# A transformer block on one core: bias kept on chip, later loads, and the query lows of one group on VectorE

**Trace summary.** The page is one execution under the profiler, slowest core; times in us unless marked ns, Lnnn a source line. Parts: engine busy times, 40 slices in busy tenths (PEclk is TensorE's granted clock), DMA queues, the critical chain, the costliest instruction groups (busy, mean ns, idle before and its releaser), DMA issues.

```text
span 2136.3 us, 31379 instructions
## 1 busy us (share of the span) xinstructions
PE 2037.1 (95%) x10860; PEld 1702.6 (80%) x10860; DVE 1402.4 (66%) x4061; ACT 850.8 (40%) x2155; POOL 824.3 (39%) x905
## 2 busy tenths in 40 slices
PE   5979999999999999999999999999999999999987
PEld 2447888888878888788888888788888888788876
DVE  4546666666666667676676666766666766766654
ACT  2324433344433444244333444334442544344431
POOL 2114434354244442444343542444424543444422
PEclk9989999999999999999999999999999999999997
DMA  8976553655656553575536555555535655365541
GB/s 325 386 250 166 150 143 129 188 141 152 179 164 160 130 169 104 180 178 149 144 131 192 133 153 178 163 161 144 162 105 183 175 156 166 120 196 133 151 143 60
DMA packets 115749, 352.20 MB, mean 165 GB/s; under 512 B 14066, under 2 KB 14226, under 8 KB 113544
## 3 DMA queue, kind: packets, MB, share of 16 engines
q1 hardware_dynamic: 112440, 339.08, 54.8%
q0 software_dynamic: 3152, 11.10, 1.3%
HBM read 220.03 MB, written 29.43 MB: 117 GB/s over the span
## 4 chain that ended last, share of the span: by engine, by line
PE 77%; DVE 10%; ACT 5%; DMA 3%; POOL 3%; issue 1%; SPq 0%; POOLq 0%; DVEq 0%; ACTq 0%
PE mb L311 15%; PE mb L313 15%; PE mb L312 15%; PE mb L417 5%; PE sk L311 5%; PE sk L313 5%; PE sk L312 5%; PE sk L406 3%; PE sk L405 3%; DVE pT L1249 2%; ACT pr L931 2%; PE mb L483 1%; DMA acc<-in_wmod 1%; DVE sk L1232 1%; DVE acc L1296 1%
## 5 line engine op out<-in xcount | busy, mean ns | idle before, releaser
L1719 POOL TENSOR_TENSOR pr<-pr,rsm 128x128 f32<-128x128 f32 (+3 forms) x512 | 368.4, 720 | 926.7 <-DVE rsm L1243 921.2
L931 ACT ACTIVATE pr<-sk,nb 128x128 f32<-128x128 f32 (+3 forms) x512 | 269.9, 527 | 446.4 <-DVE nb L1235 445.9
L1249 DVE TENSOR_TENSOR pT<-mb,pT 128x128 fp32r<-128x128 f32 (+3 forms) x512 | 236.8, 484 | 50.7 <-ACT pT L938 48.1
L1232 DVE CUSTOM_DVE_ANT_0 sk<-sk,cst 128x128 f32<-128x128 f32 (+3 forms) x512 | 249.0, 486 | 25.2 <-PE sk L406 25.2
L938 ACT ACTIVATE pT<-mb 128x128 fp32r<-128x128 f32 (+3 forms) x512 | 204.6, 437 | 106.1 <-PE mb L417 96.5
L417 PE MATMUL mb<-cst,pr 128*128 128x128 f32 x1280 | 208.2, 279 | 15.4 <-DVE qa L1178 9.0
L311 PE MATMUL sk<-kvT,qa 128*128 128x128 f32 (+3 forms) x512 | 192.9, 377 | 28.9 <-DVE pT L1249 13.5
L1178 DVE SCALAR_TENSOR_TENSOR qa<-mb,qbias,qa 128x512 fp32r<-128x512 f32 x128 | 95.2, 748 | 152.6 <-ACT qa L893 152.6
L417 PEld LDWEIGHTS mb<-cst,pr 128*128 128x128 f32 x1280 | 151.5, 142 | 37.9 <-DVE qa L1178 15.1
L1714 POOL TENSOR_TENSOR rr<-rr 128x512 fp32r<-128x512 f32 x124 | 161.1, 1320 | 28.9 <-ACT rr L926 28.9
L313 PE MATMUL sk<-kvT,qa 128*128 128x128 f32 (+3 forms) x512 | 167.5, 327 | 0.0
(11 more groups left out here) (214 smaller groups left out, 4912.2 us busy)
## 6 DMA issues: line engine op xcount, KB each, us to landing
kk<-rr SPq DMA_DIRECT2D x256, 256.0 KB, 4.7
wvo<-wvo_d SPq DMA_DIRECT2D x32, 2048.0 KB, 8.1
wp<-wp_d SPq DMA_DIRECT2D x129, 384.0 KB, 4.6
q<-rr SPq DMA_DIRECT2D x256, 128.0 KB, 3.7
wr<-wr_d SPq DMA_DIRECT2D x33, 768.0 KB, 5.8
xn<-in_x SPq DMA_DIRECT2D x16, 1024.0 KB, 10.6
pT<-base_d SPq DMA_DIRECT2D x8, 2048.0 KB, 8.0
rr<-in_heads_w SPq DMA_DIRECT2D x16, 576.5 KB, 7.8
```

The costliest lines, as they stand in the source:

```text
L931: nc.scalar.activation(pr[:, j % 2, o:o + w], sk[i][:, 0:w], ACT.Exp, bias=nb[:, j % 2, i:i + 1], scale=-1.0, accum_out=sm[:, j % 2, i:i + ...
L1232: nc.vector.tensor_tensor_reduce(ps, ps, maskt[:, S - w:S], -SCALE, 3.0e38, ALU.add, ALU.min, nmx[:, j % 2, i:i + 1]).then_inc(s_min, 1)
L1249: nc.vector.tensor_tensor(pTv[:, LO, at[0], at[1]], mb[pl.slot("m")][:, 0:w].rearrange("p (k n) -> p k n", n=P), pTv[:, HI, at[0], at[1]], ...
L1719: nc.gpsimd.tensor_tensor(pr[:, j % 2, o:o + w], pr[:, j % 2, o:o + w], rsm[:, j % 2, i:i + 1].broadcast_to([P, w]), ALU.mult).then_inc(p_ ...
```

**Starting point.**

| | before |
|---|---|
| median of 3 runs | 2132.22 us (2128.09 to 2133.17) |
| profiled execution | 2138.11 us, its span 2136.3 us |
| busy: TensorE | 2037.1 us (95%) |
| busy: VectorE | 1402.4 us (66%) |
| busy: ScalarE | 850.8 us (40%) |
| busy: GpSimd | 824.3 us (39%) |
| granted clock of TensorE, mean | 0.979 |
| `acc<-bias_d` transfers | 8 of 1024 KB, 11.5 us to landing |
| `gab<-gate_d` transfers | 8 of 512 KB, 12.1 us to landing |
| `kk<-rr` transfers | 256 of 256 KB, 4.7 us to landing |

**Task.**

```python
mod = (_silu(L0_c) @ L0_wmod).reshape(L0_c.shape[0], 6, 1, -1)
sa, ca, ga, sb, cb, gb = (mod[:, 0], mod[:, 1], mod[:, 2], mod[:, 3], mod[:, 4], mod[:, 5])
...
h = _layernorm(x, axis=-1) * (1 + ca) + sa
x = x + ga * _L0_attn_ref(h, ...)
h = _layernorm(x, axis=-1) * (1 + cb) + sb
x = x + gb * _L0_ffn_ref(h, ...)
...
queries_r = _apply_rope(heads(q_c @ W_qr + b_qr, RD))
scores = jnp.einsum('bhqd,bhkd->bhqk', q, k) * scale
probs = jax.nn.softmax(jnp.where(causal, -1000000000.0, scores), axis=-1)
return ctx @ W_o + b_o
```

**Modification.** Three edits. The bias is loaded once into a tile of its own (`biast`), and the first projected group of a batch adds it from there instead of adding to a preloaded `acc`. The loads of gates and tokens go behind the last pack of the first group in SyncE's order. In the first group of a batch the two query lows of the next group are computed by VectorE, ahead of the second score of head 3, instead of by GpSimd.

```diff
+        biast = sb("biast", [P, HID])
...
-            def acc_load():
-                sp.dma_start(acc[:, :, :], bias_d.unsqueeze(1).broadcast_to([P, NT, HID])).then_inc(acc_in, 16)
...
-            acc_load()
+            sp.dma_start(biast[:, :], bias_d.broadcast_to([P, HID])).then_inc(biast_in, 16)
...
                 if b:
                     sp.wait_ge(y_out, 16 * NT * b)
-                    acc_load()
...
                 if first:
                     after_query(h0 + 2)
                     pack(h0 + 3)
-                    batch_loads(n // NG, more)
...
                     after_query(h0 + 5)
                     pack(h0 + 6)
+                if first:
+                    batch_loads(n // NG, more)
...
+            def spin_lo(n, kind, half):
+
+                dve.wait_ge(rot_hi, told["unit", kind, n] - 1 + half)
+                dst = [qr[:, hl, half, :] if kind == QQ else kr[:, half, hl, :] for hl in (HI, LO)]
+                nc.vector.tensor_tensor(dst[LO], tmp[:, kind, half, :], dst[HI], ALU.subtract).then_inc(rot_lo, 1)
...
-            def project(t):
+            def project(t, fresh=False):
 
-                if t == 0:
-                    dve.wait_ge(acc_in, pl.at("batch") * 16 + 16)
+                if fresh and t == 0:
+                    dve.wait_ge(biast_in, 16)
+                    if pl.at("batch"):
+                        dve.wait_ge(y_done, pl.at("batch") * NT)
...
-                nc.vector.tensor_tensor(acc[:, t, :], mb[pl.slot("m")][:, :], acc[:, t, :], ALU.add).then_inc(m_free, 1)
+                base = biast[:, :] if fresh else acc[:, t, :]
+                nc.vector.tensor_tensor(acc[:, t, :], mb[pl.slot("m")][:, :], base, ALU.add).then_inc(m_free, 1)
...
                 score(3, 0)
+                if first:
+                    dve.wait_ge(rot_lo, told["unit", KK, n + 1])
+                    spin_lo(n + 1, QQ, 0)
+                    spin_lo(n + 1, QQ, 1)
                 score(3, 1)
...
(GpSimd)
-                if not last:
+                if not first and not last:
                     spin_lo(n + 1, QQ, 0)
                     spin_lo(n + 1, QQ, 1)
```

More of the change, by code:

```diff
@@ L214, in build @@
         row_d = scratch("row_d", [2, HID + FW])
-        names = ("c_in x_in wvo_in wr_in base_in ff_in gab_in acc_in brow_in "
+        names = ("c_in x_in wvo_in wr_in base_in ff_in gab_in biast_in brow_in "
                  "gate_out bias_out y_out "
@@ L223, in build @@
                  "hw_used").split()
-        (c_in, x_in, wvo_in, wr_in, base_in, ff_in, gab_in, acc_in, brow_in,
+        (c_in, x_in, wvo_in, wr_in, base_in, ff_in, gab_in, biast_in, brow_in,
          gate_out, bias_out, y_out,
@@ L1467, in _ @@
                 for half in range(2):
-                    dve.wait_ge(rot_hi, told["unit", kind, 0] - 1 + half)
-                    dst = [qr[:, hl, half, :] if kind == QQ else kr[:, half, hl, :] for hl in (HI, LO)]
-                    nc.vector.tensor_tensor(dst[LO], tmp[:, kind, half, :], dst[HI], ALU.subtract).then_inc(rot_lo, 1)
+                    spin_lo(0, kind, half)
             query(0)
@@ L1535, in group @@
                     if more:
-                        project(0)
+                        project(0, n % NG == 1)
                         rows_normed()
-                        project(1)
-                        project(2)
-                        project(3)
+                        project(1, n % NG == 1)
+                        project(2, n % NG == 1)
+                        project(3, n % NG == 1)
                 context(n, 0)
@@ L1775, in _, with group @@
                 normalise(0, i)
-            def group(n, last, more):
+            def group(n, first, last, more):
                 normalise(1, 0)
@@ L1813, in batch @@
                 for g in range(NG):
-                    group(n0 + g, g == NG - 1, more)
+                    group(n0 + g, g == 0, g == NG - 1, more)
                 if more:
```

**Outcome.** Change in run time: -0.65%.

The changed kernel takes 2117.47 us (median of 20 runs, 2111.53 to 2125.28) against 2131.94 us of the kernel before (20 runs, 2122.53 to 2142.59). The ratio is 0.9935, with a 95% interval of 0.9924 to 0.9945: 14 us, or 0.65%, faster. The profiled execution spans 2115.4 us, against 2136.3 us before. That is 20.9 us, more than the medians differ by; the profiled execution of before was one of the slower ones (2138.11 us; 19 of the 20 runs took less).

What follows compares the result with a forecast made beforehand. TensorE was taken to bound the kernel; eight batches, each with 0.5 us from an earlier score and 3.4 us from the clock, less what remains, give some 24 us: 2108 us, range 2094 to 2130.

Steps and rivals of the forecast that it cites:

- The main cause: TensorE's granted clock, 0.57 in the eight microseconds behind the second batch's pause, stays up in most batches after the change.
- The path: First group of a batch: GpSimd's query lows hold back the next head's pack; on VectorE it lands about 1.5 us sooner.
- VectorE's order: Score work behind the lows and the query eviction come about 1.3 us later, leaving two short pieces of idle time.
- the 0.5 us foreseen: Low end of the 0.5 to 1 us by which the score in a batch's first group was to start earlier.
- 8 x (0.5 + 3.4), less what remains, some 24 us: Likeliest total: eight batches, each 0.5 us from the earlier score and 3.4 us from the clock staying up.
- 3.4 us a fall: TensorE work lost to the lower clock behind the once-a-batch pause, from about 8 x 0.43.
- the bias transfer and the later loads … give about nothing: Bias, gate and token loads lie off the path, landed long before their readers, before and after: about no gain.

**Why the prediction was right, and where its sizes were off.**

The prediction was 2108 us (2094 to 2130), faster; the kernel takes 2117.47 us against 2131.94 us.

**The main cause was named rightly: the granted clock of TensorE.** Before, TensorE stood still for 0.7 and 1.6 us close together in the first group of every batch, and behind this pause the clock mostly fell for some microseconds to its lower level (0.50 of full speed between 692 and 696 us, that is 1.2 of 2.4 GHz). A batch with the fall takes 249.2 us, one without it 245.7 us, in the same execution of the same kernel. With the change the batches behind the first have no such fall and take 245.1 to 245.7 us. With the move of the query lows to VectorE alone, the kernel took 0.9925 of the time before (0.9904 to 0.9946), at a mean clock of 0.9865 against 0.9800. And with three unused matmuls put into the pause of the old kernel, where nothing useful starts any earlier, it took 0.9970 (0.9953 to 0.9986), at a mean clock of 0.9868 against 0.9825: about 7 us for the clock alone, half of the 14.4 us that the whole change gained on the same chip.

**The path was read rightly.** The profile names VectorE's `pT` as what ended the longer wait. The prediction took it to be the DMA that packs the next group's first head, held back by GpSimd's lows. The trace of before bears this out: in all eight batches the score starts within 0.2 us of that transfer's landing. With the lows on VectorE the wait is gone in all eight. The prediction also foresaw that VectorE's order would give most of it back: two waits of 1.05 and 0.89 us, for the context and for the query eviction, stand where 0.71 and 1.62 us stood. The score starts 0.4 us earlier, and at an unchanged clock a steady batch is 0.3 us shorter (245.7 to 245.4 us), against the 0.5 us foreseen.

**The term that was mis-sized is "8 x (0.5 + 3.4), less what remains, some 24 us".** 3.4 us a fall is right (249.2 - 245.7 = 3.5 us). But the falls were counted in one execution, from windows around the second batch and a wait that stood in all eight. In that same execution the clock fell behind six of the eight pauses; those of the seventh and eighth batch, as long as the others, brought no fall. And that execution took 2138.11 us, 6.2 us above the median of 20 runs. Between the two profiled executions the difference is 20.9 us, near the forecast; between the medians it is 14.5 us. How many falls the kernel before has differs by execution and by chip: its mean clock was 0.9825 over 17 runs on one and 0.9800 over 23 runs on another.

**The step that failed: "the bias transfer and the later loads … give about nothing".** In the steady batches that is so: with these edits alone a batch at full clock takes 245.5 to 246.0 us, against 245.7. But the kernel as a whole took 0.9967 of the time with them (0.9943 to 0.9991), 7 us, and its first batch 234.4 us against 240.4. Of these 6.0 us 3.5 are a clock fall that did not come in the profiled execution, and 2.5 are shorter waits. The transfer of the bias was landed long before its own reader, as the prediction says; what it left out is that in the first batch it stands in the queue, with the weights, ahead of the pack of head 2. That pack's last transfer took 14.3 to 17.4 us to land in the four profiled executions with the 1 MB bias ahead of it, and 9.8 to 12.7 us in the four with 256 KB. With the lows moved and the bias transfer left as it was, the score of that head waited 4.5 us and the clock fell behind it; with the bias on chip that wait is not there. In the kernel before the same score waited only 0.19 us, since TensorE came to it later, so this wait is what the moved lows alone would have run into, and not what the bias on chip took away from the kernel before. Later than 160 us, where the lower clock of the set-up has passed, all four profiled executions with the large transfer show a clock fall in their first batch, and none of the four with the small one. Moving the gate and token loads is the part worth nothing: put back to their old place, 2116.57 us against 2116.73.

What stays open: by itself the bias and loads part gave 7 us and the lows part 16 us, while the whole gives 14 us. The parts were run on one chip and the whole again on another, and their intervals are wide. On the second chip the profiled executions place the rest of the gain, beyond the 7 us that the unused matmuls gave: 4.1 us up to the end of the first batch and 2.4 us in the six batches behind it. How the large bias transfer lengthens the first batch of the kernel before, and what decides that the clock falls behind one pause and not behind another of the same length, was not settled.

**What to carry to other kernels.**

Where TensorE is busy 95% of the time, look for the pauses the clock falls behind, and price them by two stretches of the same work at either level, not by the pause itself: here a pause of 0.7 and 1.7 us cost 3.5 us more behind it where the clock fell. Count such falls in more than one execution. Spreading idle time in shorter pieces can be worth more than removing it: here 0.4 us of a pause were removed. And read the first round of a loop by itself before calling a transfer free: a load that no one waits for can stand in the queue ahead of one that is waited for.

**What the runs showed of the hardware that was not expected.**

Work without use made the kernel faster: six matmuls of 128x512 in the pause of each batch, whose results nobody reads, took 8 us off the whole (ratio 0.9962, 0.9940 to 0.9985), at a mean clock of 0.9850 against 0.9800.

The clock's fall behind the pause came in runs of batches, not in all or none: in one execution batches two to five took 248.9 to 249.3 us, the sixth 247.5 and the seventh 245.7, with waits of 0.71 to 0.72 and 1.62 to 1.70 us in each. Over the profiled executions, the clock fell behind the untouched pause in 7 of 16 batches (six of eight in the kernel before, one of eight with only the bias and the loads changed), in none of 32 with the lows on VectorE, in none of 8 with six unused matmuls in it, and in 1 of 8 with three: that one was in the first batch, where 1.26 us of idle time were left.

With three unused matmuls, pieces of 0.71 and 0.89 to 1.07 us, with 1.25 us of transposes and matmuls between them, kept the clock at 1.00 in the other seven batches. Pieces of 0.71 and 1.62 us with 0.55 us of transposes between them mostly did not in the profiled execution of before.
